# The first pair of heads projected and convolved in two halves of the sequences, taps straight from PSUM, tanh for alpha and beta, V and gates one stage earlier

### What does this kernel compute?

```python
h   = concat(cls, patches(x) @ W_lin.T + b) + pos      # 16 x 37 tokens x 256, patches of 16x16, F = 768
q,k,v = silu(causal_conv4(h @ Wq)), ..(Wk), ..(Wv)     # 8 heads, 128 wide (q, k), 64 (v); depthwise, 4 taps
q,k = l2norm(q), l2norm(k)
beta  = 2 * sigmoid(h @ Wb);  alpha = exp(-exp(A_log) * softplus(h @ Wa + dt_bias))   # per token and head
S_t   = alpha * (S - beta * (S k) k^T) + beta * v k^T ;  o_t = S_t q                  # scan over 37 tokens
o     = o * rsqrt(mean(o*o) + 1e-5) * o_norm_w * silu(h @ Wg)
h     = layernorm(h + o @ Wo)
h     = layernorm(h + int8_matmul(h) * scales + bias)
```

### What was edited?

Channels 0 to 3 of pair 0 are projected in halves of the sequences: half 0 of all four after two of the six patch pieces of half 1, half 1 of all four after alpha's product. Each half product has a place of its own (`PC`: `PR` and `PY` for half 0, `PA` and `PY` for half 1). ScalarE multiplies it out of PSUM by the last tap into `conv` (`first_tap`), and VectorE adds the three others out of PSUM, shifted by 1, 2 and 3 tokens (`first_taps`), so there is no `xp` for pair 0. The silus go in halves too (`first_silu`). SP issues the first `wk` and `wq` before the last four patch pieces of half 1.

Softplus becomes max(z, 0) - ln(0.5 + 0.5 tanh(|z|/2)), and beta 1 + tanh(z/2). The projection of channel 0 of pair 1 is put around the spreads of alpha. V and the gates of pair 0 are projected at the end of the first front, and ScalarE's V copy, first tap and gate silu of pair 0 stand there, behind the silu of channel 2 and before that of channel 3. All later gates move one slot up: each slot holds the next pair's, and the one in the tail goes away. Counts for channels 0 to 3 are shifted by one (`by_halves`), since they have now been signalled once more.

The core of the diff, in the order of the file:

```diff
+        PC = [(PR[:, 0, 0:HTOK], PA[:, 0, 0:HTOK]), (PR[:, 1, 0:HTOK], PA[:, 1, 0:HTOK]),
+              (PY[:, 0, 0:HTOK], PY[:, 0, 0:HTOK]), (PY[:, 1, 0:HTOK], PY[:, 1, 0:HTOK])]
+        PZ = PR[0:PARA + H, 0, 0:HTOK]
+        PB = PS[0:ROWS, 1, 0:NCP * H]
...
-            for j in range(NF):
+            for j in range(2):
+                sp.dma_start(x_sb[:, 1, j, :], xT[1, j]).then_inc(late_patch_loaded[j], 16)
+            sp.dma_start(wk_sb[:, 0, :, :], wk[0]).then_inc(wk_loaded[0], 16)
+            sp.dma_start(wq_sb[:, 0, :, :], wq[0]).then_inc(wq_loaded[0], 16)
+            for j in range(2, NF):
                 sp.dma_start(x_sb[:, 1, j, :], xT[1, j]).then_inc(late_patch_loaded[j], 16)
             for p in range(NPAIR):
-                sp.dma_start(wk_sb[:, p, :, :], wk[p]).then_inc(wk_loaded[p], 16)
-                sp.dma_start(wq_sb[:, p, :, :], wq[p]).then_inc(wq_loaded[p], 16)
+                if p > 0:
+                    sp.dma_start(wk_sb[:, p, :, :], wk[p]).then_inc(wk_loaded[p], 16)
+                    sp.dma_start(wq_sb[:, p, :, :], wq[p]).then_inc(wq_loaded[p], 16)
                 sp.dma_start(wv_sb[:, p, :, :], wv[p]).then_inc(wv_loaded[p], 16)
...
+            def first_tap(c, half):
+                act.wait_ge(proj_done[c], half + 1)
+                act.activation(conv[c][:, half * HTOK:(half + 1) * HTOK], PC[c][half], ACT.Copy,
+                               scale=tap_sb[:, c * KS + KS - 1:c * KS + KS]).then_inc(conv0_made[c], 1)
+
+            def first_silu(c, half):
+                act.wait_ge(conv_tap[c], 3 * half + 3)
+                act.activation(KQ[c // 2][:, half * HSEQ:(half + 1) * HSEQ, c % 2, 0:T],
+                               conv[c][:, half * HTOK:(half + 1) * HTOK].rearrange("p (n t) -> p n t", t=T),
+                               ACT.Silu).then_inc(silu_done[c], 1)
...
-            def softplus_exp():
+            def softplus_tanh():
                 act.wait_ge(alphaz_done, 1)
-                act.activation(zabs[:, :], PY[0:PARA + H, 0, 0:HTOK], ACT.Abs, bias=adt_sb[:, 1:2]).then_inc(alpha_act, 1)
+                act.activation(zabs[:, :], PZ, ACT.Abs, bias=adt_sb[:, 1:2]).then_inc(alpha_act, 1)
                 act.wait_ge(alpha_act, 2)
-                act.activation(zexp[:, :], zabs[:, :], ACT.Exp, scale=-1.0).then_inc(alpha_act, 1)
+                act.activation(ztanh[:, :], zabs[:, :], ACT.Tanh, scale=0.5).then_inc(alpha_act, 1)
 
             def softplus_log():
                 act.wait_ge(alpha_act, 3)
-                act.activation(zln[:, :], zexp[:, :], ACT.Ln, bias=1.0).then_inc(alpha_act, 1)
+                act.activation(zln[:, :], ztanh[:, :], ACT.Ln, bias=adt_sb[:, 2:3], scale=0.5).then_inc(alpha_act, 1)
...
-            def exp_beta():
+            def tanh_beta():
                 act.wait_ge(beta_done, 1)
-                act.activation(ebeta[:, :], PR[0:ROWS, 0, 0:NCP * H], ACT.Exp, scale=-1.0).then_inc(beta_act, 1)
+                act.activation(tbeta[:, :], PB, ACT.Tanh, scale=0.5).then_inc(beta_act, 1)
 
             act.wait_ge(small_loaded, 16 * 5)
...
-            copy_xp(0, 0)
-            tap0(0, 0)
-            softplus_exp()
-            copy_xp(1, 0)
-            tap0(1, 0)
+            for c in range(4):
+                first_tap(c, 0)
+            for c in range(4):
+                first_silu(c, 0)
+            softplus_tanh()
+            first_tap(0, 1)
             softplus_log()
-            copy_xp(2, 0)
-            tap0(2, 0)
-            copy_xp(3, 0)
-            tap0(3, 0)
+            first_tap(1, 1)
+            first_tap(2, 1)
+            first_tap(3, 1)
             exp_alpha()
-            exp_beta()
-            silu(0, 0)
-            silu(1, 0)
-            silu(2, 0)
-            silu(3, 0)
+            tanh_beta()
+            for c in range(4):
+                first_silu(c, 1)
...
-                if back:
+                if u > 0:
                     copy_xp(4, u)
...
-                    gate(u - 1)
+                    gate(u)
...
+                if u < 0:
+                    copy_xp(4, v)
+                    tap0(4, v)
+                    gate(v)
...
-            gate(u - 1)
+            gate(u)
             copy_o(0, u)
             copy_o(1, u)
-            gate(u)
 
...
+            def first_taps(c, half):
+                src = PC[c][half].rearrange("p (n t) -> p n t", t=T)
+                y_c = conv[c][:, half * HTOK:(half + 1) * HTOK].rearrange("p (n t) -> p n t", t=T)
+                for back in range(1, KS):
+                    if back == 1:
+                        dve.wait_ge(conv0_made[c], half + 1)
+                    else:
+                        dve.wait_ge(conv_tap[c], 3 * half + back - 1)
+                    i = c * KS + KS - 1 - back
+                    dve.scalar_tensor_tensor(y_c[:, :, back:T], src[:, :, 0:T - back], tap_sb[:, i:i + 1], y_c[:, :, back:T],
+                                             ALU.mult, ALU.add).then_inc(conv_tap[c], 1)
...
-                dve.tensor_scalar(ebeta1[:, :], ebeta[:, :], 1.0, None, ALU.add).then_inc(beta_dve, 1)
-                dve.wait_ge(beta_dve, 1)
-                dve.reciprocal(rbeta[:, :], ebeta1[:, :]).then_inc(beta_dve, 1)
-                dve.wait_ge(beta_dve, 2)
-                dve.tensor_scalar(beta[:, :, :].rearrange("p n h -> p (n h)"), rbeta[:, :], 2.0, None, ALU.mult).then_inc(beta_dve, 1)
+                dve.tensor_scalar(beta[:, :, :].rearrange("p n h -> p (n h)"), tbeta[:, :], 1.0, None, ALU.add).then_inc(beta_dve, 1)
...
-            taps(0, 0)
+            embed(0)
+            for c in range(4):
+                first_taps(c, 0)
+            embed(1)
             softplus_max()
-            taps(1, 0)
+            first_taps(0, 1)
             softplus_sum()
-            taps(2, 0)
-            taps(3, 0)
+            for c in range(1, 4):
+                first_taps(c, 1)
...
+            def first_project(c, half):
+                wt, landed, h = w_of[c]
+                pe.wait_ge(landed[0], 16)
+                if half == 1 and c > 1:
+                    pe.wait_ge(conv_tap[c], 3)
+                for k in range(DC):
+                    mm = pe.matmul(PC[c][half], wt[:, 0, k, h * KD:(h + 1) * KD],
+                                   hT[:, k, half * HTOK:(half + 1) * HTOK], start=(k == 0), stop=(k == DC - 1))
+                mm.then_inc(proj_done[c], 1)
...
+                pe.wait_ge(conv_tap[0], 3)
...
-            read[:] = [(h_step, 7), (h_step, 9)]
-            project(0, 0)
+            patches(0, range(NF))
+            patches(1, range(2))
+            pe.wait_ge(h_step, 7)
+            for c in range(4):
+                first_project(c, 0)
+            patches(1, range(2, NF))
+            pe.wait_ge(h_step, 9)
             alpha_of()
-            project(1, 0)
+            for c in range(4):
+                first_project(c, 1)
             beta_of()
-            project(2, 0)
-            project(3, 0)
+            read[:] = [(conv_tap[0], 6), (conv_tap[1], 6)]
             pe.wait_ge(cst_loaded, 16)
             pe.wait_ge(sel_loaded, 16)
-            pe.wait_ge(alpha_act, 5)
...
+                if not back:
+                    project(0, w, (0,))
                 spread_alpha(0, v)
                 spread_alpha(1, v)
+                if not back:
+                    project(0, w, (1,))
                 scores(0, v)
-                if back:
+                if u > 0:
                     project(4, u)
-                else:
-                    project(0, w)
...
                     project(2, w)
                     project(3, w)
+                    project(4, v)
+                    gates(v)
...
-                        gates(u, (0,))
+                        gates(v, (0,))
...
-            gates(u - 1, (0,))
+            gates(u, (0,))
...
-            gates(u)
```

More of the change, by code:

```diff
@@ L70, in rows_of, with by_halves @@
     return P if n < NT - 1 else TAIL
+def by_halves(c):
+    return 1 if c < 4 else 0
 def group_of(n):
@@ L453, in square_q @@
             def square_q(h, v):
[L454 removed]
+                act.wait_ge(silu_done[2 * h + 1], v + 2)
                 if v > 0:
@@ L624, in _, with embed @@
                 dve.tensor_copy(hv[:, m, :, 0], clsp[:, m:m + 1].broadcast_to([P, NSEQ])).then_inc(h_step, 1)
-            for half in range(2):
+            def embed(half):
                 for m in range(DC):
@@ L986, in _, with patches @@
                 pe.matmul((PY, PR, PS, PA)[i // 2][:, i % 2, :], warm[:, 0:P], warm[:, :], start=True, stop=True)
-            for half in range(2):
-                for j in range(NF):
+            def patches(half, chunks):
+                for j in chunks:
                     if half == 0:
@@ L1012, in project @@
                 for half in halves:
-                    take(half, xp_copied[c], 2 * w + half + 1)
+                    take(half, xp_copied[c], 2 * (w - by_halves(c)) + half + 1)
                     for k in range(DC):
```

(16 more changed lines are left out.)

40 lines of the change are left out of this document (19 added, 21 removed).

### Where does the old version spend its time?

How to read it: one execution, slowest core, us unless ns; L and a number is a source line. 1 busy time by engine, 2 the same in 40 slices (tenths; PEclk the granted TensorE clock), 3 DMA queues, 4 the chain that set the end, 5 groups by cost and what they waited for, 6 DMA issues and landing times.

```text
span 203.7 us, 5552 instructions
## 1 busy us (share of the span) xinstructions
PE 171.7 (84%) x2323; PEld 129.1 (63%) x2324; DVE 145.0 (71%) x331; ACT 89.4 (44%) x186; POOL 45.6 (22%) x57
## 2 busy tenths in 40 slices
PE   7999947998269999999999998959999999982430
PEld 3676724775157877687887685946688867861210
DVE  0112989179896979889899989998783862628593
ACT  2003889324836362569372566430364111404702
POOL 8004007022000220000570000390000600606351
PEclk9999996699958999999999999999999999999555
DMA  6999900000000000000000000000000000000003
GB/s 155 278 304 296 387 22 0 3 0 0 3 3 0 3 0 3 3 3 0 3 2 3 3 3 0 5 0 3 3 2 3 3 3 3 0 0 0 0 2 119
DMA packets 7023, 8.28 MB, mean 41 GB/s; under 512 B 1439, under 2 KB 5487, under 8 KB 6999
## 3 DMA queue, kind: packets, MB, share of 16 engines
q1 hardware_dynamic: 6373, 7.84, 12.2%
q10 hardware_dynamic: 626, 0.10, 0.3%
HBM read 7.33 MB, written 0.61 MB: 39 GB/s over the span
## 4 chain that ended last, share of the span: by engine, by line
PE 73%; DVE 8%; issue 7%; POOL 3%; ACT 3%; DMA 2%; SPq 1%; POOLq 0%; DVEq 0%
PE PA L1015 21%; PE PY L1151 15%; PE PA L1026 4%; PE PS L1174 4%; PE PS L1080 4%; PE PR L1104 3%; PE PY L1080 2%; PE PA L995 2%; PE PS L995 2%; DMA wlin_sb<-wlin 2%; PE PR L1088 2%; PE PR L1097 2%; POOL x_sb L396 2%; DVE conv L640 2%; PE PR L1059 1%
## 5 line engine op out<-in xcount | busy, mean ns | idle before, releaser
L640 DVE SCALAR_TENSOR_TENSOR conv<-xp,tap_sb,conv 128x592 f32<-128x592 f32 x60 | 49.8, 832 | 4.4 <-ACT conv L436 3.6
L427 ACT ACTIVATE xp<-PA 128x296 f32<-128x296 f32 x40 | 16.5, 421 | 50.1 <-PE PA L1015 49.9
L373 POOL TENSOR_TENSOR onrm<-omean,mhalf_c 104x8 f32<-104x8 f32 x8 | 14.4, 1864 | 84.6 <-DVE omean L778 84.6
L1151 PEld LDWEIGHTS PY<-y,ZP 40*40 40x40 f32 x768 | 22.4, 113 | 7.1 <-DVE y L767 3.6
L1151 PE MATMUL PY<-y,ZP 40*40 40x64 f32 x768 | 25.7, 218 | 0.0
L767 DVE TENSOR_TENSOR y<-R,PY 104x512 f32<-104x512 f32 x24 | 16.4, 683 | 8.7 <-PE PY L1151 8.7
L1015 PE MATMUL PA<-hT,wk_sb 128*128 128x296 f32 x64 | 19.3, 442 | 0.0
L369 POOL TENSOR_TENSOR kn<-n,half_c 104x16 f32<-104x16 f32 x4 | 11.7, 2913 | 32.0 <-DVE n L690 32.0
L1015 PE MATMUL PA<-hT,wq_sb 128*128 128x296 f32 x64 | 18.4, 425 | 0.0
L436 ACT ACTIVATE conv<-xp,tap_sb 128x592 f32<-128x592 f32 x20 | 15.8, 791 | 0.7
L451 ACT ACTIVATE KQ<-conv 128x592 f32<-128x592 f32 x16 | 11.0, 705 | 11.7 <-DVE conv L640 11.7
(11 more groups left out here) (165 smaller groups left out, 300.8 us busy)
## 6 DMA issues: line engine op xcount, KB each, us to landing
x_sb<-xT SPq DMA_DIRECT2D x12, 144.0 KB, 3.2
wk_sb<-wk SPq DMA_DIRECT2D x4, 256.0 KB, 7.1
wq_sb<-wq SPq DMA_DIRECT2D x4, 256.0 KB, 7.2
wlin_sb<-wlin SPq DMA_DIRECT2D x6, 128.0 KB, 3.4
wv_sb<-wv SPq DMA_DIRECT2D x4, 128.0 KB, 7.1
wg_sb<-wg SPq DMA_DIRECT2D x4, 128.0 KB, 7.1
wo_sb<-wo SPq DMA_DIRECT2D x1, 512.0 KB, 6.4
out_rows<-res SPq DMA_DIRECT2D x1, 384.0 KB, 2.6
```

Source lines behind the costliest of these rows:

```text
L373: gp.tensor_tensor(onrm[h][:, :], omean[h][:, :], mhalf_c[0:ROWS, :], ALU.pow).then_inc(onrm_made, 1)
L427: act.activation(dst[:, half * HSEQ:(half + 1) * HSEQ, 0:T], PA[:, half, 0:HTOK].rearrange("p (n t) -> p n t", t=T), ACT.Copy).then_inc(xp ...
L640: dve.scalar_tensor_tensor(y_c, xp[c][:, j:j + NSEQ * TP].rearrange("p (n t) -> p n t", t=TP)[:, :, 0:T], tap_sb[:, i:i + 1], y_c, ALU.mul ...
L1151: mm = pe.matmul(PY[r, h, n * VD:(n + 1) * VD], ZP[h][r, n, at:at + TP], y[h][r, n, :] if j else R[r, n, h, :], start=True, stop=True)
```

### How long did it take before?

| | |
|---|---|
| median of 3 runs | 206.45 us (205.44 to 206.74) |
| the profiled execution | 205.67 us, its span 203.7 us |
| mean granted clock of TensorE | 0.93 |
| TensorE busy | 171.7 us, 84% of the span |
| VectorE busy | 145.0 us, 71% |
| ScalarE busy | 89.4 us, 44% |
| GpSimd busy | 45.6 us, 22% |

### What happened to the run time?

Change in run time: -3.5%.

The changed kernel takes **199.25 us** (median of 4 runs, 198.6 to 202.53), the kernel before in the same job 206.3 (205.44 to 206.74): ratio 0.965, interval [0.959, 0.971]. The forecast was 196.3, the range 194.2 to 200.2. Of the 10.1 us forecast 7.0 came. In this document medians and ranges take in all executions, while ratios leave out those more than 1.5% above the fastest of their kernel, so the two can differ where a kernel's executions spread.

The account below looks back on a forecast made before the run. It took waits among TensorE, ScalarE and VectorE to bound the front, VectorE's triangular chain the next stretch, then TensorE nearly everything. Terms 6.5 + 1.85 + 1.75 = 10.1 us gave 196.3 us, range 194.2 to 200.2.

Parts of the forecast that it names:

- Term 1: Front up to pair 0's block scales: earlier first scores, no projection behind them, no half clock; 6.5 us.
- Term 2: First triangular stretch: V projection and gates of pair 0 fill TensorE's wait, second scores of pair 1 come 1.85 us sooner.
- Term 3: Tail: the last gates (1.99) are gone from the chain, so the last transposes start 1.75 us sooner.
- four patch pieces of the second half (11.13 to 13.07): Front on TensorE: these pieces start at the old end of the first half, 11.13, followed by four half projections.
- TensorE's clock at full until the tail: Sign expected in the new profile; the clock at half after 50 us would show the prediction wrong.
- Rival 1: Clock falls in the two new pauses, before pair 0's V projection and gates; price 2.9 us, 199.2; chance 0.13.
- Weights late: Front: first K and Q weights land after they are needed, costing 1.4 us, 197.7; chance 0.07.
- half the front: Some front hand-over runs late, term 1 falls to 3.2 and the sum to 6.8, 199.6; chance 0.09.
- dear half taps: VectorE from 14.6: half taps out of PSUM cost as much as whole ones or more; 208.8 at 1.04 each; chance 0.04.

Follow-up runs that it names:

- early_patches: The changed kernel with TensorE's wait for the five small transfers moved behind the first eight patch pieces; 200.96 us, ratio 0.960 to the kernel before.
- before_warm: The kernel before with 13 and 16 filler products on TensorE in two pauses of the old front; 206.83 us, ratio 0.986.
- after_again: The changed kernel run once more, unaltered, in another job for a second profile; 201.62 us, ratio 0.975 to the kernel before.

### Why was the prediction right, and where it was wrong?

The median of 199.25 lies inside the range of 194.2 to 200.2, but that is partly luck. The sum was 3 us too good, the loss that filled the range was none of those it was made for, and the same kernel in the second job, at 201.62, lay outside it with a gain of 4.6.

- **Term 1, 6.5: right in size.** 6.6 measured, and in every version with the change's front the block scales stand 25.7 behind the first half of the patches, as forecast (36.85 less 11.13). Its parts: 2.2 of it is the clock, which fillers alone give; about 2 is taps beside patches, 1.1 the tanh forms. The remainder, some 1.3, was not taken apart; the projection of pair 1, priced at 3.37 between the scores, was not put back by itself.
- **Term 2, 1.85: right in sign, wrong in cause.** 1.4 came, and at equal clock it is -0.4. The sum's 2.78 for the V projection was a price at a fallen clock, and so were the first scores ahead of it (2.29, at full clock 1.23). Taking away the pause was the gain, not taking away the projection.
- **Term 3, 1.75: right**, 1.8 measured.
- **The step that failed first** is the start of the front's sum, "four patch pieces of the second half (11.13 to 13.07)": it takes the old end of the first half as given. The order of TensorE's instructions shows only products, and I did not follow the unchanged line of the wait, which now has the patches behind it. Cost 1.0 to 2.7.
- **The step that failed second** is "TensorE's clock at full until the tail". I asked of the two new pauses whether the clock would hold, and not of the old ones, though all of them moved. It fell in an old pause, for 3.0 us in the profiled execution of the change and 6.1 in that of early_patches. Rival 1 named another place, and that its price of 2.9 is close is chance: it was added up from other products.
- **Not seen at all**: the fetch at the end, 0.9.
- Weights late, half the front, dear half taps: none of them. No wait for weights is on the chain, and half taps took 0.50 to 0.52.

Added up for the profiled execution: 9.8 less 2.7, 3.0 and 1.0 gives 3.1, the 3.0 between the spans within rounding. In the second profile the start cost 1.7 less and the fall the same. What the fastest executions, at 198.6, were spared was not profiled; their mean granted clock, 0.939, is that of the profiled one, 0.940.

### What carries over to other kernels?

Price a pause of TensorE by what runs behind it at half clock, for the old pauses as well as for the new, and before calling a moved block a gain compare with a kernel whose pauses are filled: here 3.7 of the 7 us could be had by fillers alone. When instructions are moved, list the waits of each engine too, for an unchanged wait can get new work behind it. And measure a changed kernel in more than one job before believing its median: here two of them differ by 2.4 us. Spare work belongs where an engine waits for another's chain (the last norms), not among its own serial steps.

### What did the runs show of the hardware that was not expected?

- The same pause, with TensorE busy 1.36 to 1.41 of 3.00 us, left the clock at full in the kernel before, and was followed by half clock in both profiles of the change. It fell too in early_patches, which differs from the change at the start only, and in before_warm, which differs from the kernel before in two filled pauses of the front only. So either work more than 70 us ahead of a pause has a say in what it costs, or chance has; one or two profiles of each kernel do not tell. What decides is not settled; with the pause filled (TensorE busy 2.66 or 2.67 of 3.00), the clock held in all nine profiles.
- The first patch rows can take twice their time at the start of an execution: none in the kernel before and in after_again, three in the change, one to three in most of the others, with or without a pause ahead of them. The granted clock of the windows reads 1.00 there in every profile, so this loss shows only in durations.
- With one instruction fetch (about 8 KB) among its last packets the last output landed 3.0 to 3.1 us after its issue, without it 2.2. Which engine's fetch it was is inferred from VectorE's count alone.
